# Moving the values product of an attention unit behind the next unit's second fills

## The diff under test

TensorE: except in the last unit of all, the values product of the preceding unit stands behind the second slot's fills, just ahead of the shift. VectorE: the division that belongs to it comes one unit later, straight behind the maximum, in unit 2 behind the first slot's fills; the low part of the output is always made behind the shift (before, in unit 1 and in unit 5 of the last group, straight behind the maximum). ScalarE: the high part of the output stands between the two slots' fills, no longer behind the exponential. In the usual groups `o1` and `c0` change places in the second slot of unit 1, and with them their PSUM banks.

```diff
     SLOTS = ((("o0",), ("v1",), ("c1", "x0"), ("q0",), ("q1",), ("xa",), ("k3", "xt"), ("f2",)),
-             (("v0",), ("c0", "o1"), ("x1", "k0"), ("k1",), ("h0", "h1"), ("k2",), ("f0", "f1"), ("f3",)))
+             (("v0",), ("o1", "c0"), ("x1", "k0"), ("k1",), ("h0", "h1"), ("k2",), ("f0", "f1"), ("f3",)))
...
+    def ends(it, u):
+
+        return it is FINAL and u == UG - 1
...
                     for name in it.slots[0][u]:
                         do_fill(it, name)
+                    if not (isinstance(g, int) and g == 0 and u < 2):
+                        turn_out(g * UG + (u - 1), (u - 2) % UG % 2, (u - 2) % UG // 2)
...
-                    first = isinstance(g, int) and g == 0 and u == 0
-                    if not first and not last_unit:
-                        pu = (u - 1) % UG
-                        turn_out(g * UG + u, pu % 2, pu // 2)
...
                     turned = not (isinstance(g, int) and g == 0 and u < 2)
-                    turn_first = u == 1 or it is FINAL and u == 5
-                    if turned and turn_first:
-                        turn_lo(g * UG + (u - 1), u % 2, (u - 2) % UG // 2)
+                    if turned and u != 2:
+                        out_norm(g * UG + (u - 1))
                     next_x(it, u)
...
                     for name in it.slots[0][u]:
                         if name not in after_shift:
                             do_fill(it, name)
+                    if turned and u == 2:
+                        out_norm(g * UG + (u - 1))
...
-                    if turned and not turn_first:
+                    if turned:
                         turn_lo(g * UG + (u - 1), u % 2, (u - 2) % UG // 2)
-                    if not (isinstance(g, int) and g == 0 and u == 0):
+                    if ends(it, u):
                         out_norm(g * UG + u)
...
-                        probs_v(g * UG + u, pu % 2, pu // 2)
-
+                        probs_v(g * UG + u, (u - 1) % UG % 2, (u - 1) % UG // 2)
+
+                    if ends(it, u):
+                        values()
                     pe.wait_ge(max_done, g * UG + (u + 1))
                     tr(turn[:, 0:P], top[:].rearrange("p r n -> p (r n)"), ident[:]).then_inc(max_turned, 1)
                     for name in it.slots[1][u]:
                         do_fill(it, name)
                     if it is FINAL and u in LAST_BEGUN:
                         do_fill(it, *LAST_BEGUN[u])
+                    if not ends(it, u):
+                        values()
                     pe.wait_ge(shift_done, g * UG + (u + 1))
```

More of the change, by code:

```diff
@@ L663, in iteration @@
                         do_fill(it, name)
-                    last_unit = it is FINAL and u == UG - 1
-                    if last_unit:
+                    if ends(it, u):
                         turn_out(g * UG + u, (u - 1) % UG % 2, (u - 1) % UG // 2)
@@ L1264, in iteration, with values @@
                         do_fill(it, name)
-                    first = isinstance(g, int) and g == 0 and u == 0
-                    pu = (u - 1) % UG
-                    if not first:
+                    def values():
+                        if isinstance(g, int) and g == 0 and u == 0:
+                            return
                         if u in (1, UG // 2 + 1):
```

## The program it belongs to

```python
x = x + attention(layernorm(x), ctx, ctx)       # below
x = x + ffn(layernorm(x))                       # x @ W.T + b + one of four low-rank products, picked by a gate

def attention(q, k, v):
    qh, kh, vh = (proj(t, W, b) for ...)        # (b, H, s, dk, M), then + 0.1 * amp * (t @ interference)
    scores = einsum('bhqdm,bhkdm->bhqkm', qh, kh) / sqrt(dk)
    weights = softmax(scores, axis=3)
    out = einsum('bhqkm,bhkdm->bhqdm', weights, vh)
    return out.reshape(b, s, dm) @ Wo.T + bo
```

## Where the time went without the edit

| | |
|---|---|
| time, median of three runs | 530.79 us (529.85 to 535.62) |
| the profiled execution, its own time | 535.08 us |
| its span | 533.3 us |
| TensorE busy | 498.2 us, 93% |
| VectorE busy | 401.9 us, 75% |
| ScalarE busy | 239.4 us, 45% |
| granted TensorE clock, mean | 0.98 |
| chain that ended last | PE 76%, DVE 13%, ACT 5% |

### Profiler output for the unedited kernel

One profiled execution on the slowest core, in us unless ns is written; L12 is line 12 of the kernel. 1 busy time (PEld: TensorE's weight loads), 2 busy tenths in 40 slices (PEclk: granted clock), 3 DMA queues, 4 the chain that ended last, 5 costly groups with the idle time before them and its releaser, 6 DMA issues.

```text
span 533.3 us, 16029 instructions
## 1 busy us (share of the span) xinstructions
PE 498.2 (93%) x7018; PEld 435.3 (82%) x7018; DVE 401.9 (75%) x946; ACT 239.4 (45%) x515; POOL 143.3 (27%) x126
## 2 busy tenths in 40 slices
PE   4998699999999999999999999999999999977985
PEld 4986597779987889789987989788987988766865
DVE  4668956987878877986878877886888786886753
ACT  1553554535532664346433663355425563263311
POOL 1168204142121604051231504070323303050010
PEclk9999989999999999999999999999999999998987
DMA  7901200010010200120010200120010001000011
GB/s 241 340 5 41 69 12 3 1 59 25 1 42 2 82 1 2 41 81 2 2 42 4 78 2 2 41 80 3 2 41 3 2 2 42 1 1 2 2 41 39
DMA packets 12636, 19.77 MB, mean 37 GB/s; under 512 B 3540, under 2 KB 3540, under 8 KB 12568
## 3 DMA queue, kind: packets, MB, share of 16 engines
q1 hardware_dynamic: 9344, 12.47, 7.1%
q10 hardware_dynamic: 3224, 6.29, 3.5%
HBM read 14.57 MB, written 4.19 MB: 35 GB/s over the span
## 4 chain that ended last, share of the span: by engine, by line
PE 76%; DVE 13%; ACT 5%; DMA 2%; issue 1%; POOL 1%; DVEq 0%; ACTq 0%; SPq 0%
PE fill L1095 40%; PE s_exp L1300 9%; PE o_ps L1235 6%; PE o_ps L1242 4%; PE s_exp L1297 3%; PE turn L1275 3%; DVE v_blk L804 2%; DVE rden L931 2%; PE s_max L1259 2%; PE fill L1159 2%; ACT hT_xbo L541 2%; ACT actT_hi L542 1%; PE s_max L1088 1%; PE fill L1107 1%; DVE actT_lo L767 1%
## 5 line engine op out<-in xcount | busy, mean ns | idle before, releaser
L668 ACT ACTIVATE prob<-s_exp 128x1024 f32<-128x1024 f32 x64 | 65.9, 1030 | 161.2 <-PE s_exp L1300 161.2
L430 POOL TENSOR_TENSOR k_top<-qk,chan_mask 128x1024 fp32r<-128x1024 f32 x31 | 58.8, 1896 | 172.7 <-ACT qk L548 147.4
L998 DVE TENSOR_REDUCE top<-s_max 128x16 f32<-128x1024 f32 x64 | 77.7, 1214 | 12.7 <-PE s_max L1259 12.3
L1300 PE MATMUL s_exp<-qk_masked 64*128 64x128 f32 x1024 | 72.2, 281 | 0.0
L483 POOL TENSOR_TENSOR x_y<-x_y,bf_row 128x512 f32<-128x512 f32 x16 | 20.5, 1281 | 175.1 <-DVE x_y L881 139.9
L931 DVE RECIPROCAL rden<-o_ps 128x128 f32<-128x128 f32 x64 | 61.1, 954 | 5.0 <-PE o_ps L1242 3.8
L1300 PEld LDWEIGHTS s_exp<-qk_masked 64*128 64x128 f32 x1024 | 63.2, 190 | 0.0
L1013 DVE TENSOR_SCALAR shift<-turn 128x128 bf16<-128x128 f32 x64 | 18.5, 289 | 50.2 <-PE turn L1275 49.9
L619 ACT ACTIVATE qk_masked<-qk,chan_mask 128x256 f32<-128x256 f32 x124 | 55.6, 498 | 0.0
L548 ACT ACTIVATE qk<-fill,bqk 128x256 f32<-128x256 f32 x64 | 28.5, 471 | 46.4 <-PE fill L1095 46.4
L1235 PE MATMUL o_ps<-prob,ones 128*32 128x128 f32 x1024 | 42.1, 283 | 3.7 <-DVE o_sb L933 2.2
(11 more groups left out here) (183 smaller groups left out, 1228.1 us busy)
## 6 DMA issues: line engine op xcount, KB each, us to landing
c_in<-in_ctx_dram SPq DMA_DIRECT2D x7, 512.0 KB, 3.6
x_in<-in_x_dram SPq DMA_DIRECT2D x7, 512.0 KB, 3.5
out_dram<-x_y SPq DMA_DIRECT2D x7, 512.0 KB, 2.8
qk<-in_L_xattn_Wk_dram ACTq DMA_DIRECT2D x1, 1024.0 KB, 6.2
qk_masked<-in_L_xattn_Wq_dram ACTq DMA_DIRECT2D x1, 1024.0 KB, 9.8
v_blk<-in_L_xattn_Wv_dram ACTq DMA_DIRECT2D x1, 1024.0 KB, 13.6
hT_xbo<-in_L_xattn_Wo_dram ACTq DMA_DIRECT2D x1, 1024.0 KB, 16.1
x_y<-in_L_ffn_W_dram ACTq DMA_DIRECT2D x1, 1024.0 KB, 19.7
```

The costliest lines, as they stand in the source:

```text
L430: nc.gpsimd.tensor_tensor(k_top[b % 2][:], k_sb[par][:, :, toks].unsqueeze(2).broadcast_to([P, KC, M, S]), chan_mask[:].unsqueeze(1).unsqu ...
L668: nc.scalar.activation(prob[:].rearrange("p a b c n -> p (a b c n)"), s_exp[:].rearrange("p a b c n -> p (a b c n)"), ACT.Exp, scale=SCALE)\
L998: nc.vector.tensor_reduce(top[:, :, 0:2 * M], s_max[:].rearrange("p r k m s -> p r (k m) s"), AX.X, ALU.max)\
L1300: last = mm(s_exp[:, r, kbl, mp, :], k_chan[b % 2][rows, kb, 2 * mp:2 * mp + 2].rearrange("p m s -> p (m s)"), q_par[b % 2][rows, kb].rear ...
```

## Timing with the edit

New time over old: 1.047, so slower.

The changed kernel takes 559.02 us (median of four runs, 553.47 to 559.94), the kernel before, run beside it, 532.88 us (529.85 to 535.62). The ratio is 1.047, 95% interval 1.041 to 1.053: slower by 26 us. The profiled executions show it as 558.1 us of span against 533.3 us.

What follows compares the result with a forecast made beforehand. The matrix engine (PE) was taken as the limit from 60 to 500 us. About 16 us lost in six usual groups, plus perhaps 3 in the last, less 5.7 won, gave +13 us: 544 us, range 535 to 551.

Steps and rivals of the forecast that it cites:

- the two places: Unit 1, where o1 waits for the low part, and unit 2, where waits lose their cover: 2.6 to 2.9 us per usual group.
- The first term: Losses in units 1 and 2 of the six usual groups: 2.6 to 2.9 us each, about 16 us.
- the last group: Last group, whose units 2 to 4 have few fills: adds perhaps 3 us of loss.
- the 5.7 us: PE's waits ahead of the values product and the shift, all eight groups: the most the move can give back, 5.7 us.
- Unit 1: PE, halfway through o1, waits 1.6 to 1.9 us for the low part VectorE now makes later.
- Unit 2: Values product no longer covers waits for eviction of two transposed fills ahead of the maxima: about 1.0 us lost.
- The opposite case: Low part late but other work behind it shrinks; both losses under 1 us per group, the 5.7 us win: 528 us.

## Afterwards

### Why the prediction was wrong

The direction was right (slower, forecast with 0.78) and so were the two places, but the time was 559.0 us where 544 us had been given with a range to 551 us. (A group has eight units, 0 to 7; the second to the seventh group are the usual ones.) Main cause of the 26 us: the order of VectorE's work in unit 1. The low part of the previous group's last output now comes behind the division, a normalisation, v1's eviction (1.72 us) and the shift, and TensorE stands still for 1.81 us in the middle of `o1`, the fill that needs it, in each of the usual groups and for 2.2 us in the last. With that low part alone put directly behind the division, the kernel took 540.8 us, 18 us less. The second cause is the missing cover in unit 2 and in the last group: with the values product alone put back there, the kernel took 546.5 us, 12.5 us less. With both put back it took 524.1 us.

The forecast added the losses of the usual groups, a loss of the last group and a gain, to +13 us; the profiled spans differ by 24.8 us. The first term held. The steps that failed are the other two: the last group, put at 3 us, lost 9.0 us, and the 5.7 us booked as won were not won. Point by point:

- Unit 1 was forecast to wait 1.6 to 1.9 us. It waits 1.81 us. The step held.
- Unit 2 was forecast to lose about 1.0 us, since the values product no longer covers the maximum and the evictions. It takes 7.09 us instead of 6.10. The step held, in its size partly by luck: 1.0 us is the length of the values product and was taken as what it covers, while the two waits that turned up are 0.29 and 0.45 us. With the values product put back in unit 2 of every group and in units 2 to 7 of the last, unit 2 took 5.90 us. The six usual groups together lose 15.9 us, as against the 16 us of the forecast.
- "The last group, whose units 2 to 4 have few fills, adds perhaps 3." This is the step that missed most. From its unit 1 to the start of its unit 7 the last group takes 51.22 us instead of 42.18, +9.0 us. Half of it is more waiting and half is the same matmuls run longer at a lower granted clock. The same stretch of the two kernels, before and after (busy us of PE, its weight loads, VectorE, ScalarE and GpSimd, then granted clock):

```profile
458.45:500.63 42.18, 35.33 (x562) 29.14 (x560) 32.84 (x85) 19.18 (x43) 7.01 (x5) 0.96 0.01 2
```

```profile
475.08:526.30 51.22, 39.87 (x563) 32.89 (x560) 33.38 (x86) 19.51 (x43) 7.01 (x5) 0.87 0.01 1
```

  PE is busy 4.5 us longer with the same work and idle 4.5 us longer (51.22 - 39.87 = 11.35 us against 6.85 us). The longer busy time lies in units 2, 3 and 6 (1.4, 1.7 and 1.4 us), whose mean granted clock fell from 1.00 to 0.82, 0.75 and 0.80. The forecast had looked at units 2 to 4, which lose 5.1 us, and had given a wait the price of its own length. It left out unit 1 of that group, which loses 2.3 us by the same late low part, and unit 6, which loses 2.8 us behind a wait of 1.9 us for a normalisation (`xn`) that comes later (unit 5 gains 1.2 us); with the low part alone put back the same wait of 1.9 us stood there, the clock stayed at 1.00, and unit 6 took 7.00 us instead of 8.53. How much of the 9.0 us belongs to which cause cannot be split: the low part alone gave back 6.7 us there, the values product alone 7.8 us.
- "Less the 5.7 us": all waits ahead of the values product and the shift were booked as won. In the kernel before only 0.3 us of them lay in each usual group, the rest ahead of the second group and in the last. In the fifth group the six units other than 1 and 2 gain 0.08 us in sum: units 0, 3, 5 and 7 gain 0.95 us, units 4 and 6 lose 0.27 and 0.60 us. In those two the values product had also kept two fills of one PSUM bank (a part of the memory that TensorE writes to) apart. PE now waits there for ScalarE's eviction of `q1` and `k3`, 0.4 and 0.5 us, 5.3 us in the six groups; the values product put back in these units was not tried. The Trainium skill, "Perfetto Trace Analysis", section "Matmuls", asks that independent matmul groups rotate through PSUM banks so that the eviction of one overlaps the matmuls of the next. The fills do rotate, over two banks, and these waits show that in this kernel two are only enough while something else runs in between.
- Not in the sum at all: a wait can cost more than it lasts. One unit 1 in the profile of the changed kernel took 12.53 us against 10.96 us in the others, at a mean granted clock of 0.86 against 1.00.

The opposite case, that the moved work itself is worth some 5 us, came out in its size, but not for its reason. With the low part early in unit 1 and the values product in its old place in unit 2 and in units 2 to 7 of the last group, but in its new place everywhere else, the kernel took 524.1 us, 1.5% (0.8 to 2.1%) below the kernel before. Of the 11.0 us between the two profiled spans, 5.1 us lie in the six usual groups (58.18 us against 58.96 for one), which ran at a granted clock of 1.00 in both kernels: that much is the new order. In the last group and behind it the clock differs as well (0.96 and 0.83 before, 1.00 and 0.94 then), and the two were not separated. The 5.1 us are not the waits that were to be won, of which a usual group had 0.3 us. Unit 1 for one, in which the profile of the kernel before lists no wait of PE, went from 9.40 to 8.93 us; why it is shorter stays open.

### What to carry to other kernels

A block of work that stands between two others on the busiest engine covers waits that no profile shows, because they do not happen; before moving it, list for each unit what must be ready behind it, and at which time the other engines have it. When a consumer is moved forward, look at where its producer stands in the order of its own engine: the place of one instruction on VectorE decided some 18 us here. A gain read from waits should be looked up group by group: 5.7 us in all were only 0.3 us in a usual group. The Trainium skill, "Perfetto Trace Analysis", section "Optimization Strategy", advises to find the gaps of the engine one optimizes and the instruction that ends each; here that worked on the kernel after, while the gaps of the kernel before (0.3 us in a group) told almost nothing about the move.

### What the runs showed of the hardware

The same wait of 1.81 us in the same place was followed in some groups by full clock and in others by a granted clock of 0.50, the lower of the two levels (1.2 instead of 2.4 GHz). In the profile of the changed kernel it was one of seven units 1, here that one and the next (columns as above):

```profile
104.92:117.45 12.53, 10.70 (x112) 8.35 (x109) 7.88 (x17) 3.13 (x6) 2.64 (x3) 0.86 0.01 2
167.92:178.87 10.95, 9.14 (x111) 7.21 (x109) 7.43 (x15) 3.13 (x6) 1.68 (x2) 1.00 0.01 2
```

With the values product put back in unit 2 and in the last group it was six of seven, though nothing between the start of unit 1 and its wait had been changed on TensorE. Each fall cost about 1.5 us, nearly as much as the wait. What decides between the two was not tried. At the lower level 512-column passes followed each other after 0.42 to 0.43 us, at the upper after 0.23 us. The Trainium skill, "TensorE: Matmul & The Clock Gate", section "Wait — 56ns, not 53.3ns?", gives 426.7 ns and 215.7 ns for that; the trace agrees with the first, and at full clock it is some 0.02 us slower.
